# Unread products in TensorE's queue at the waits of a Macaron block

## The chip, the cores and the metric

The kernel runs on one core of one Trainium2 chip. The metric is the time of one execution on the device in microseconds (us). TensorE does matrix products and transposes; VectorE, ScalarE and GpSimd work beside it; SyncE issues most of the DMA transfers. In rows of the trace they are PE (PEld for its weight loads), DVE, ACT, POOL and SP. Each engine works its own queue in order, and engines wait for one another on semaphores.

## What is computed

A block of three layers on 2 sequences of 1024 tokens, 512 wide, each layer with a layer norm ahead and added to its input. The first and third are the same mixture of experts (8 routed experts, two per token, and one shared), added with weight one half; the middle one is a state-space (Mamba-2) layer with 64 heads.

```python
x = x + 0.5 * _L0_ffn_ref(_layernorm(x), router_w, wg, wu, wd, sg_w, ...)
x = x + _L0_attn_ref(_layernorm(x), W_in, conv_w, conv_b, dt_bias, A_log, ...)
x = x + 0.5 * _L0_ffn_ref(_layernorm(x), router_w, wg, wu, wd, sg_w, ...)

# _L0_ffn_ref
scores, top_idx = jax.lax.top_k(x @ router_w.T, 2)
h = silu(einsum('td,edi->eti', x, wg)) * einsum('td,edi->eti', x, wu)
y = einsum('eti,eid->etd', h, wd)            # weighted by the scores of the two picks
se = silu(x @ sg_w + sg_b) * (x @ su_w + su_b) @ sd_w + sd_b

# _L0_attn_ref (Mamba-2, chunks of 64)
z, xBC, dt = split(x @ W_in.T)
xBC = silu(conv4(xBC) + conv_b);  dt = softplus(dt + dt_bias)
y = chunked_scan(xBC, dt, -exp(A_log)) + D_param * x
out = rms_norm(y * silu(z)) * norm_w @ W_out.T
```

## The kernel before

The kernel is three phases, `ffn_phase("ffn1")`, `mamba_phase`, `ffn_phase("ffn2")`, with a barrier of all engines between them. In each phase the queue of every engine is written out by hand in program order; nothing reorders it. The activations `x` stay in on-chip memory as 16 tiles of 128 tokens (`x[:, t, :]`).

An expert phase has three parts for TensorE. The opening (`columns_l`, `score`, `log_columns`, `count`) transposes the 16 normalized tiles and computes the router's scores in four quarters; VectorE ranks them, and GpSimd scatters the token rows to slots in main memory. Then come 55 ticks, one per tile of 128 rows: tiles below `FIRST` (9) are half of the shared expert's, tiles from `FIRST` to `LAST` (48) are routed, loaded from the slots by SyncE into `xs`, and the last are the other shared ones. `tick(g)` does `inner(g)` (gate and up products, lines 897 to 901), `rows_h(g-1)` (line 909), `columns(g+2)` (four transposes, line 869, into the bank `p_tj`) and `outer(g-2)` (lines 934 to 939). So `columns(9)`, the first that needs a routed tile and the semaphore `s_xs`, is issued in tick 7. In the last part GpSimd gathers the results back.

The middle phase handles the two sequences one after the other (`k` = 0, 1). Each has a prologue and then a loop over groups of heads, two `slot`s per group. The prologue of TensorE is, in order: transposes of the normalized input (line 154, for `k` = 0), `dt_columns` (2023), transposes of `dt_t` (2132), `project_bc` (1959 to 1961), for `k` = 1 `mean_square` of the sequence before (2098), `project_x` for two column tiles (1959 to 1961), the cumulative sums (2148, 2150, 2154), transposes and products of B and C (2164, 2169), `project_z`, `rows` (2009) and the first `slot` (`recur`: 2042, 2046, 2051). VectorE's convolution steps (lines 1665, 1670), ScalarE's and GpSimd's work stand between them.

Of the kernel before, what the change touches and what calls it, by code (L numbers as in the profile page):

```python
# [17 lines left out]
P = 128  # L18
# [3 lines left out]
TPB = BLK // P  # L22
# [155 lines left out]
def ffn_phase(nc, phase, x, hidden, w, out, slots_in, slots_out, sem):  # L178
# [3 lines left out]
    E, _, I = w["wg"].shape  # L182
    IT = I // P
    T = x.shape[1]
# [13 lines left out]
    with ctx:  # L198
# [44 lines left out]
        p_gu, p_dn = ps("p_gu", [P, 2, 2 * I]), ps("p_dn", [P, 2, D])  # L243
# [3 lines left out]
        p_lg = ps("p_lg", [P, 2 * T * 2 * E])  # L247
# [15 lines left out]
        s_acc, s_y = sem("acc"), sem("y")  # L263
# [569 lines left out]
        def _(pe):  # L833
# [18 lines left out]
            def log_columns(q):  # L852
                pe.wait_ge(s_logrow, q + 1)
                for t in range(q * TPB, (q + 1) * TPB):
                    mm = pe.transpose(p_log[:, t, :, :].rearrange("p a e -> p (a e)"),
                                      log_rows[q % 2][:, t % TPB * P:(t % TPB + 1) * P], ident[0:2 * E, 0:2 * E])
                mm.then_inc(s_logcol, 1)

            def columns(g):
                if shared(g):  # L860
                    src = xn[:, tile_of(g), :]
                else:
                    j = g - FIRST
                    pe.wait_ge(s_xs[j % XS], 16 * (j // XS + 1))
                    src = xs[:, j % XS, :]
                if g > HALF:
                    pe.wait_ge(s_xglo, g - HALF)
                for k in range(KT):
                    mm = pe.transpose(p_tj[:, k, :], src[:, k * P:(k + 1) * P], ident[:, :])  # L869
                mm.then_inc(s_tj, 1)  # L870
# [80 lines left out]
            def count(half):  # L951
# [4 lines left out]
                pe.matmul(p_total[half].rearrange("p (e t) -> p e t", e=E), ones16[:, :], both, start=True,  # L956
                          stop=True).then_inc(s_counted, 1)

            pe.wait_ge(s_const, 2)
            for t in range(T):  # L960
                columns_l(t)
                if t == TPB + 2:
                    pe.wait_ge(s_const, 8)
                if t > TPB and t % TPB == 2:
                    score(t // TPB - 1)
                if t == HALF + 6:
                    pe.wait_ge(s_const, 16)
                    count(0)
                if t > TPB and t % TPB == 3:
                    log_columns(t // TPB - 1)  # L970
            pe.wait_ge(s_bias, 6)
            tick(0)
# [15 lines left out]
def mamba_phase(nc, phase, x, batches, w, spent):  # L988
# [7 lines left out]
    DI, _ = w["out_t"].shape  # L996
# [3 lines left out]
    T = x.shape[1] // batches  # L1000
# [5 lines left out]
    CPB = TPB  # L1006
# [8 lines left out]
    with ctx:  # L1015
# [938 lines left out]
        def _(pe):  # L1954
# [58 lines left out]
            def dt_columns(k, b):  # L2013

                pe.wait_ge(lns.s_lo, k * T + (b + 1) * TPB)
                if b == 0:
                    pe.wait_ge(s_split_z, k * (4 * G + 2) + 2)
                elif k > 0:
                    pe.wait_ge(s_y, k * UNITS * CPB)
                c = slice(b * BLK, (b + 1) * BLK)  # L2020
                for kk in range(KT):
                    for j, (a, ww) in enumerate([(xt_lo, in_hi), (xt_hi, in_lo), (xt_hi, in_hi)]):
                        mm = pe.matmul(p_dt_t[b], ww[:, CT, kk, 0:HEADS], a[:, kk, c],
                                       start=(kk == 0 and j == 0), stop=(kk == KT - 1 and j == 2))
                mm.then_inc(s_dtt, 1)
# [67 lines left out]
            def mean_square(k):  # L2093
# [5 lines left out]
                                   start=True, stop=True)  # L2099
                mm.then_inc(s_var, 1)  # L2100

            pe.wait_ge(s_const, 6)
            for k in range(batches):
                V0 = k * CONVS
# [9 lines left out]
                if k == 0:  # L2114
                    layer_norm_of(0)
                    lns.transposes(pe, k, range(TPB))
                    pe.wait_ge(s_small, SMALL)
                    for i in range(TAPS):
                        pe.transpose(p_taps[:, :, i], tap_rows.rearrange("j (p k) -> j p k", k=TAPS)[:, :, i],
                                     ident[0:CONV_TILES, 0:CONV_TILES])  # L2120
                    pe.transpose(p_bias, bias_rows, ident[0:CONV_TILES, 0:CONV_TILES])
                    pe.transpose(p_norm, norm_rows, ident[0:DI // P, 0:DI // P]).then_inc(s_turned, 1)
                    dt_columns(0, 0)
                    lns.transposes(pe, k, range(TPB, TPB + 2))
                    project_bc(0, 0)
                    lns.transposes(pe, k, range(TPB + 2, T))
                dt_columns(k, 1)
                if k > 0:
                    project_out(k - 1, G - 1, NB - 1, (0,))
# [8 lines left out]
                project_bc(0, 1)  # L2138
                if k > 0:
                    project_out(k - 1, G - 1, NB - 1, (2, 3))  # L2140
                for ct in range(CT):
                    project_bc(1, ct)
                if k > 0:
                    mean_square(k - 1)
                for ct in range(CT):
                    project_x(k, 0, 0, ct, first=True)
                pe.wait_ge(s_soft, k * SOFT_STEPS + SOFT_STEPS)
# [4 lines left out]
                for j, bank in enumerate((p_tr[0:HEADS, :], p_y_next[0:HEADS, :])):  # L2152
                    for t in range(4):
                        mm = pe.transpose(bank[:, t * P:(t + 1) * P], cum[:, 4 * j + t, :], ident[:, :])
                    mm.then_inc(s_cumt, 1)

                pe.wait_ge(s_vec, VECTORS)
                pe.wait_ge(s_xs, (V0 + NB) * CT)
                pe.wait_ge(s_clamp, (k + 1) * 2)
# [14 lines left out]
                pe.wait_ge(s_browc, (k + 1) * 2)  # L2174
                for j in range(2):
                    rows(k, 0, 0, j, first=True)
                slot(k, 0, 0, first=True)
                slot(k, 0, 1, second=k == 0)
                with pe.Fori(1, G - 1) as gi:
# [56 lines left out]
```

## Time and profile before

| | |
|---|---|
| time, median of 3 runs (lowest to highest) | 2554.06 us (2552.08 to 2556.68) |
| time of the profiled execution | 2553.27 us |
| its span, first to last instruction | 2551.5 us |
| mean granted TensorE clock | 0.959 |
| TensorE busy | 2306.7 us (90%) |
| VectorE busy | 1727.2 us (68%) |
| GpSimd busy | 1472.6 us (58%) |
| ScalarE busy | 1431.8 us (56%) |

Busy time is that of instructions on the engine; waits, branches and DMA issues are not in it. A granted clock of 1.00 is 2.4 GHz and 0.50 is 1.2 GHz, and the mean of 0.959 says that TensorE spent about 8% of the span at the lower level.

### The profile page before, as it was taken

What the parts mean: (1) busy time and instruction counts of PE and PEld (TensorE: products, weight loads), DVE (VectorE), ACT (ScalarE), POOL (GpSimd) and SP (SyncE); (2) the same over time, 40 slices, a digit from 0 to 9 for tenths busy, and PEclk for the clock granted to TensorE, in tenths of its full rate; (3) what the DMA queues carried; (4) which work ended last, traced back from release to release, by engine and by line L of the source; (5) the groups of instructions that cost most, each with busy time, mean ns of one, the idle gap of its engine ahead of it and who ended that gap; (6) DMA issues with size and microseconds to landing.
All of it is one profiled execution on the core that took longest, in us unless ns stands there. A gap on an engine that the chain in (4) does not pass through costs nothing. (4 is left out here: it accounts for less than half of the span.)

```text
span 2551.5 us, 44170 instructions
## 1 busy us (share of the span) xinstructions
PE 2306.7 (90%) x11910; PEld 1795.3 (70%) x11910; DVE 1727.2 (68%) x3568; ACT 1431.8 (56%) x2891; POOL 1472.6 (58%) x1306
## 2 busy tenths in 40 slices
PE   5899877899999999999878999999999998589987
PEld 3677655677777777777656777777777776367765
DVE  6422276687878787778867878787878786742225
ACT  5133324677767766776536767676767675513331
POOL 2866231666666666666416666666666664287623
PEclk9999988999999999999888999999999998799999
DMA  8665331343343334433204433443334331266535
GB/s 332 236 179 162 120 109 43 95 106 87 86 93 104 86 86 92 105 86 86 73 10 98 103 89 87 94 101 88 90 93 106 87 86 38 71 231 190 157 122 164
DMA packets 204906, 285.33 MB, mean 112 GB/s; under 512 B 16289, under 2 KB 148459, under 8 KB 204817
## 3 DMA queue, kind: packets, MB, share of 16 engines
q1 hardware_dynamic: 185936, 219.18, 32.2%
q0 software_dynamic: 18880, 65.02, 8.3%
q8 instruction: 48, 0.79, 0.1%
q14 instruction: 42, 0.34, 0.0%
HBM read 225.43 MB, written 58.72 MB: 111 GB/s over the span
## 5 line engine op out<-in xcount | busy, mean ns | idle before, releaser
L1297 POOL TENSOR_TENSOR mamba_mix<-mamba_mix,mamba_scores 128x512 f32<-128x512 f32 x256 | 330.5, 1291 | 279.9 <-ACT mamba_mix L1481 279.9
L1959 PE MATMUL mamba_p_proj<-mamba_xt_lo,mamba_in_hi 128*128 128x512 f32 x1056 | 465.5, 441 | 18.3 <-DVE mamba_bc L1670 11.7
L1960 PE MATMUL mamba_p_proj<-mamba_xt_hi,mamba_in_hi 128*128 128x512 f32 x1056 | 418.1, 396 | 0.0
L1961 PE MATMUL mamba_p_proj<-mamba_xt_hi,mamba_in_lo 128*128 128x512 f32 x1056 | 418.0, 396 | 0.0
L1477 ACT ACTIVATE mamba_mix<-mamba_cum_l,mamba_cum_g 128x128 f32<-128x128 f32 x1024 | 324.5, 390 | 0.1
L1665 DVE SCALAR_TENSOR_TENSOR mamba_xs<-mamba_p_proj,mamba_taps,mamba_xs 128x511 f32<-128x511 f32 (+2 forms) x384 | 285.6, 744 | 43.6 <-ACT mamba_xs L1411 34.6
L1291 POOL TENSOR_TENSOR mamba_xend<-mamba_xdt,mamba_to_end_g 128x512 f32<-128x512 f32 x128 | 160.5, 1254 | 214.1 <-DVE mamba_xdt L1723 214.1
L1696 DVE TENSOR_TENSOR mamba_total<-mamba_p_out,mamba_total 128x512 f32<-128x512 f32 x256 | 177.0, 692 | 147.5 <-PE mamba_p_out L1995 143.1
L654 DVE TENSOR_TENSOR ffn_h<-ffn_p_gu,ffn_sil 128x256 f32<-128x256 f32 x110 | 46.9, 426 | 312.8 <-ACT ffn_sil L539 293.4
L1959 PEld LDWEIGHTS mamba_p_proj<-mamba_xt_lo,mamba_in_hi 128*128 128x128 f32 x1056 | 202.5, 192 | 72.6 <-DVE mamba_bc L1670 12.3
L1961 PEld LDWEIGHTS mamba_p_proj<-mamba_xt_hi,mamba_in_lo 128*128 128x128 f32 x1056 | 201.3, 191 | 45.5
L1960 PEld LDWEIGHTS mamba_p_proj<-mamba_xt_hi,mamba_in_hi 128*128 128x128 f32 x1056 | 202.5, 192 | 40.4
L2042 PE MATMUL mamba_p_y<-mamba_bc,mamba_state 128*128 128x128 f32 x1024 | 171.4, 291 | 60.5 <-POOL mamba_mix L1297 32.4
L2042 PEld LDWEIGHTS mamba_p_y<-mamba_bc,mamba_state 128*128 128x128 f32 x1024 | 142.3, 194 | 113.5 <-issue 70.8
L539 ACT ACTIVATE ffn_sil<-ffn_p_gu 128x256 f32<-128x256 f32 x110 | 42.2, 384 | 318.4 <-PE ffn_p_gu L901 232.4
L1993 PE MATMUL mamba_p_out<-mamba_out_lo,mamba_g_hi 128*128 128x512 f32 x512 | 210.4, 411 | 8.5 <-issue 5.0
L1309 POOL TENSOR_TENSOR mamba_decayed<-mamba_state,mamba_exp_last_g 128x256 f32<-128x256 f32 x256 | 166.2, 649 | 88.5 <-DVE mamba_state L1746 88.4
L1442 ACT ACTIVATE mamba_g_hi<-mamba_zs,mamba_norm_w 128x512 fp32r<-128x512 f32 x128 | 92.3, 724 | 201.9 <-DVE mamba_zs L1684 195.3
L1994 PE MATMUL mamba_p_out<-mamba_out_hi,mamba_g_hi 128*128 128x512 f32 x512 | 203.9, 398 | 0.0
L1995 PE MATMUL mamba_p_out<-mamba_out_hi,mamba_g_lo 128*128 128x512 f32 x512 | 203.9, 398 | 0.0
L1282 POOL TENSOR_TENSOR mamba_square_sum<-mamba_square_sum,mamba_zs 128x512 f32<-128x512 f32 x128 | 168.9, 1319 | 27.9 <-ACT mamba_zs L1465 27.6
L2051 PE MATMUL mamba_p_st<-mamba_xend,mamba_b_rows 128*128 128x256 f32 x512 | 183.3, 440 | 0.0
(335 smaller groups left out, 5487.0 us busy)
## 6 DMA issues: line engine op xcount, KB each, us to landing
mamba_cum_l<-mamba_cum_rows SPq DMA_DIRECT2D x128, 512.0 KB, 6.1
mamba_rise<-mamba_exp_rows SPq DMA_DIRECT2D x256, 128.0 KB, 5.6
ffn_xs<-slots_in SPq DMA_DIRECT2D x78, 256.0 KB, 2.7
slots_out<-ffn_y SPq DMA_DIRECT2D x78, 256.0 KB
mamba_raw_x<-in_t SPq DMA_DIRECT2D x34, 512.0 KB, 7.4
mamba_raw_z<-in_t SPq DMA_DIRECT2D x32, 512.0 KB, 8.1
mamba_raw_out<-out_t SPq DMA_DIRECT2D x32, 512.0 KB, 3.7
slots_out<-ffn_xs SPq DMA_DIRECT2D x1, 9984.0 KB
```

The source lines that it names most:

```text
L1297: pool.tensor_tensor(mix[:, c % 2, :, :], mix[:, c % 2, :, :], scores[:, b * CPB + c, :].unsqueeze(1).broadcast_to([P, GH, P]), ALU.mult). ...
L1477: ins = act.activation(mix[:, c % 2, h, :], cum_l[:, c // 2, h, c % 2 * P:(c % 2 + 1) * P], ACT.Relu, bias=cum_g[:, b * CPB + c, h:h + 1], ...
L1665: dve.scalar_tensor_tensor(dst[:, i:BLK], p_proj[:, ct, 0:BLK - i], tap[:, 0, j:j + 1], dst[:, i:BLK], ALU.mult, ALU.add).then_inc(s_conv, 1)
L1696: dve.tensor_tensor(total[:, tile, :], p_out[:, t % 2, :], total[:, tile, :], ALU.add).then_inc(s_acc, 1)
L1959: pe.matmul(bank, in_hi[:, piece, kk, :], xt_lo[:, kk, c], start=(kk == 0), stop=False)
L1960: pe.matmul(bank, in_hi[:, piece, kk, :], xt_hi[:, kk, c], start=False, stop=False)
L1961: last = pe.matmul(bank, in_lo[:, piece, kk, :], xt_hi[:, kk, c], start=False, stop=(kk == KT - 1))
L1993: pe.matmul(p_out[:, t % 2, :], g_hi[:, ct, c], out_lo[:, ct, :], start=(ct == 0), stop=False)
L1994: pe.matmul(p_out[:, t % 2, :], g_hi[:, ct, c], out_hi[:, ct, :], start=False, stop=False)
L1995: last = pe.matmul(p_out[:, t % 2, :], g_lo[:, ct, c], out_hi[:, ct, :], start=False, stop=(ct == CT - 1))
L2042: pe.matmul(p_y[:, c % 2, 1, ct, :], state[:, 2 * ct:2 * ct + 2, :].rearrange("p h d -> p (h d)"), bc[:, 1, s:s + P], start=True, stop=True)
L2051: pe.matmul(p_st[:, 0:GC], b_rows[:, b * CPB + c, :], xend[:, c, :, :].rearrange("p h d -> p (h d)"), start=True, stop=True).then_inc(s_st, 1)
```

## The change

A helper `keep_busy(bank, n)` is added to the TensorE queues of `ffn_phase` and `mamba_phase`. It issues n products of 128x128 by 128x512 of the last tile of `x` into a bank that is free at that place; nothing reads them and they raise no semaphore. They number 8 at the first routed tile of each expert phase; 8, 3 and 4 in the opening of the second one (`hidden is None` holds only there); in the middle phase 7 at the start, then 1, 2, 4, 3, 2 in the prologue of the first sequence and 3, 6, 3, 2 in that of the second, 64 in all. One wait is added, on `s_y` ahead of the three.

```diff
--- before.py
+++ after.py
@@ -861,6 +861,8 @@
                     src = xn[:, tile_of(g), :]
                 else:
                     j = g - FIRST
+                    if j == 0:
+                        keep_busy(p_lg[:, :], 8)
                     pe.wait_ge(s_xs[j % XS], 16 * (j // XS + 1))
                     src = xs[:, j % XS, :]
                 if g > HALF:
@@ -956,6 +958,13 @@
                 pe.matmul(p_total[half].rearrange("p (e t) -> p e t", e=E), ones16[:, :], both, start=True,
                           stop=True).then_inc(s_counted, 1)
 
+            def keep_busy(bank, n):
+
+                for _ in range(n):
+                    pe.matmul(bank, x[:, T - 1, 0:P], x[:, T - 1, :], start=True, stop=True)
+
+            if hidden is None:
+                keep_busy(p_gu[:, 0, :], 8)
             pe.wait_ge(s_const, 2)
             for t in range(T):
                 columns_l(t)
@@ -967,6 +976,8 @@
                     pe.wait_ge(s_const, 16)
                     count(0)
                 if t > TPB and t % TPB == 3:
+                    if hidden is None and t // TPB < 3:
+                        keep_busy(p_gu[:, t // TPB % 2, :], t // TPB + 2)
                     log_columns(t // TPB - 1)
             pe.wait_ge(s_bias, 6)
             tick(0)
@@ -2099,6 +2110,12 @@
                                    start=True, stop=True)
                 mm.then_inc(s_var, 1)
 
+            def keep_busy(bank, n):
+
+                for _ in range(n):
+                    pe.matmul(bank, x[:, batches * T - 1, 0:P], x[:, batches * T - 1, :], start=True, stop=True)
+
+            keep_busy(p_out[:, 1, :], 7)
             pe.wait_ge(s_const, 6)
             for k in range(batches):
                 V0 = k * CONVS
@@ -2124,6 +2141,11 @@
                     lns.transposes(pe, k, range(TPB, TPB + 2))
                     project_bc(0, 0)
                     lns.transposes(pe, k, range(TPB + 2, T))
+                if k == 0:
+                    keep_busy(p_out[:, 1, :], 1)
+                else:
+                    pe.wait_ge(s_y, k * UNITS * CPB)
+                    keep_busy(p_y_next, 3)
                 dt_columns(k, 1)
                 if k > 0:
                     project_out(k - 1, G - 1, NB - 1, (0,))
@@ -2138,10 +2160,13 @@
                 project_bc(0, 1)
                 if k > 0:
                     project_out(k - 1, G - 1, NB - 1, (2, 3))
+                if k == 0:
+                    keep_busy(p_out[:, 1, :], 2)
                 for ct in range(CT):
                     project_bc(1, ct)
                 if k > 0:
                     mean_square(k - 1)
+                keep_busy(p_out[:, 1, :], 4 if k == 0 else 6)
                 for ct in range(CT):
                     project_x(k, 0, 0, ct, first=True)
                 pe.wait_ge(s_soft, k * SOFT_STEPS + SOFT_STEPS)
@@ -2154,6 +2179,7 @@
                         mm = pe.transpose(bank[:, t * P:(t + 1) * P], cum[:, 4 * j + t, :], ident[:, :])
                     mm.then_inc(s_cumt, 1)
 
+                keep_busy(p_out[:, 1, :], 3)
                 pe.wait_ge(s_vec, VECTORS)
                 pe.wait_ge(s_xs, (V0 + NB) * CT)
                 pe.wait_ge(s_clamp, (k + 1) * 2)
@@ -2174,6 +2200,7 @@
                 pe.wait_ge(s_browc, (k + 1) * 2)
                 for j in range(2):
                     rows(k, 0, 0, j, first=True)
+                keep_busy(p_y_flat, 2)
                 slot(k, 0, 0, first=True)
                 slot(k, 0, 1, second=k == 0)
                 with pe.Fori(1, G - 1) as gi:
```

TensorE's queue around the first routed tile, the same in both expert phases (`p_ht` and `p_dn` are banks of `rows_h` and `outer`, `xs` the routed tiles, line numbers move by 2). Before:

```order
L901 MATMUL ffn_p_gu<-ffn_in_hi,ffn_in_lo 128x512
L909 MATMUL ffn_p_ht<-ffn_ident,ffn_h 128x128 [waits ffn_hlo,ffn_h]
L909 MATMUL ffn_p_ht<-ffn_ident,ffn_h 128x128
L869 MATMUL ffn_p_tj<-ffn_ident,ffn_xs 128x128 [waits ffn_xglo,ffn_xs0]
L869 MATMUL ffn_p_tj<-ffn_ident,ffn_xs 128x128 x3
L934 MATMUL ffn_p_dn<-ffn_bias_out,ffn_ones 128x512 [waits ffn_acc,ffn_hlo,ffn_out]
```

After:

```order
L903 MATMUL ffn_p_gu<-ffn_in_hi,ffn_in_lo 128x512
L911 MATMUL ffn_p_ht<-ffn_ident,ffn_h 128x128 [waits ffn_hlo,ffn_h]
L911 MATMUL ffn_p_ht<-ffn_ident,ffn_h 128x128
L964 MATMUL ffn_p_lg<-x 128x512 x8
L871 MATMUL ffn_p_tj<-ffn_ident,ffn_xs 128x128 [waits ffn_xglo,ffn_xs0]
L871 MATMUL ffn_p_tj<-ffn_ident,ffn_xs 128x128 x3
L936 MATMUL ffn_p_dn<-ffn_bias_out,ffn_ones 128x512 [waits ffn_acc,ffn_hlo,ffn_out]
```

The eight products stand between the transposes of `h` and the first transposes that wait for `xs0`.

TensorE's queue from the barrier into the second expert phase (`p_tl` and `p_tj` are banks for transposes of the normalized tiles `xn`). Before:

```order
L1015 UNCONDITIONAL_BRANCH
L832 UNCONDITIONAL_BRANCH [waits barrier_Pool_Activation_PE_DVE_SP_release]
L839 MATMUL ffn_p_tl<-ffn_ident,ffn_xn 128x128 [waits ffn_xn,ffn_const]
L839 MATMUL ffn_p_tl<-ffn_ident,ffn_xn 128x128 x3
L839 MATMUL ffn_p_tj<-ffn_ident,ffn_xn 128x128 [waits ffn_xn]
```

After:

```order
L1026 UNCONDITIONAL_BRANCH
L832 UNCONDITIONAL_BRANCH [waits barrier_Pool_Activation_PE_DVE_SP_release]
L964 MATMUL ffn_p_gu<-x 128x512 x8
L839 MATMUL ffn_p_tl<-ffn_ident,ffn_xn 128x128 [waits ffn_xn,ffn_const]
L839 MATMUL ffn_p_tl<-ffn_ident,ffn_xn 128x128 x3
L839 MATMUL ffn_p_tj<-ffn_ident,ffn_xn 128x128 [waits ffn_xn]
```

The eight products stand behind the barrier and ahead of the wait for the constants and the first tile.

TensorE's queue at `project_x` of the second sequence, behind `mean_square` (the rows into `p_out`). Before:

```order
L2098 MATMUL mamba_p_out<-mamba_ones,mamba_square_sum 128x2 [waits mamba_acc,mamba_sqs]
L2098 MATMUL mamba_p_out<-mamba_ones,mamba_square_sum 128x2 x7
L1959 MATMUL mamba_p_proj<-mamba_xt_lo,mamba_in_hi 128x512 [waits mamba_split_x,mamba_conv]
L1960 MATMUL mamba_p_proj<-mamba_xt_hi,mamba_in_hi 128x512
L1961 MATMUL mamba_p_proj<-mamba_xt_hi,mamba_in_lo 128x512
```

After:

```order
L2109 MATMUL mamba_p_out<-mamba_ones,mamba_square_sum 128x2 [waits mamba_acc,mamba_sqs]
L2109 MATMUL mamba_p_out<-mamba_ones,mamba_square_sum 128x2 x7
L2116 MATMUL mamba_p_out<-x 128x512 x6
L1970 MATMUL mamba_p_proj<-mamba_xt_lo,mamba_in_hi 128x512 [waits mamba_split_x,mamba_conv]
L1971 MATMUL mamba_p_proj<-mamba_xt_hi,mamba_in_hi 128x512
L1972 MATMUL mamba_p_proj<-mamba_xt_hi,mamba_in_lo 128x512
```

The six products use the bank `p_out` between `mean_square` and the wait for the convolution.

## Rows read from the trace of the kernel before

**Rows 1.** Windows: start:end length, busy (instructions) PE PEld DVE ACT POOL, PEclk, DMA.

```profile
103.00:301.00 198.00, 194.87 (x939) 153.99 (x938) 57.89 (x118) 68.02 (x148) 123.21 (x77) 1.00 0.54 161
...
379.71:390.05 10.34, 8.91 (x31) 5.55 (x32) 6.69 (x14) 2.39 (x4) 2.39 (x2) 0.50 0.48 154
...
435.96:441.25 5.29, 5.29 (x25) 5.29 (x26) 0.69 (x1) 5.26 (x9) 0.00 (x0) 0.50 0.47 99
...
452.47 1.23 PE L2042 MATMUL mamba_p_y<-mamba_bc,mamba_state 128*128 128x128 f32 x4 [3.18 <-POOL mamba_mix L1297]
...
1285.03:1287.65 2.62, 2.62 (x7) 1.43 (x8) 0.00 (x0) 0.00 (x0) 0.00 (x0) 0.50 0.00 0
...
2185.10:2188.74 3.64, 3.64 (x16) 3.24 (x16) 2.92 (x12) 2.55 (x5) 0.72 (x6) 0.50 0.42 156
...
2273.00:2470.00 197.00, 192.17 (x917) 152.32 (x917) 57.24 (x118) 66.35 (x145) 125.22 (x79) 0.99 0.54 164
```

**Rows 2.** Timeline, TensorE: first work after waits: start, us, operation, [idle before <-releaser].

```profile
379.71 1.09 PE L154 MATMUL mamba_p_y<-mamba_ident,mamba_xs 128*128 128x128 f32 x4 [11.51 <-DVE mamba_xs L131]
...
397.65 0.44 PE L2023 MATMUL mamba_p_y<-mamba_xt_lo,mamba_in_hi 128*64 128x512 f32 x1 [2.05 <-DVE mamba_xt_lo L138]
...
435.96 1.09 PE L2164 MATMUL mamba_p_y<-mamba_ident,mamba_bc 128*128 128x128 f32 x4 [4.05 <-DVE mamba_to_end L1919]
...
452.47 0.80 PE L2042 MATMUL mamba_p_y<-mamba_bc,mamba_state 128*128 128x128 f32 x2 [3.18 <-POOL mamba_mix L1297]
...
1285.03 0.69 PE L2023 MATMUL mamba_p_y<-mamba_xt_lo,mamba_in_hi 128*64 128x512 f32 x1 [3.77 <-DVE mamba_xt_lo L138]
...
1315.95 0.80 PE L1959 MATMUL mamba_p_proj<-mamba_xt_lo,mamba_in_hi 128*128 128x512 f32 x1 [7.11 <-DVE mamba_bc L1670]
...
2185.10 1.09 PE L839 MATMUL ffn_p_tl<-ffn_ident,ffn_xn 128*128 128x128 f32 x4 [13.29 <-POOL ffn_ones L437]
...
2202.28 0.60 PE L855 MATMUL ffn_p_lg<-ffn_ident,ffn_h 16*128 16x16 f32 x4 [5.11 <-ACT ffn_h L522]
...
2213.97 0.61 PE L855 MATMUL ffn_p_lg<-ffn_ident,ffn_sil 16*128 16x16 f32 x4 [5.84 <-ACT ffn_sil L522]
```

**Rows 3.** Timeline and source view of line 2148, a 32-bit float product of 128x512.

```profile
428.11 1.02 PE L2148 MATMUL mamba_p_y<-mamba_scores,mamba_causal 128*128 128x512 f32 x2
...
L2148 PE MATMUL mamba_p_y<-mamba_scores,mamba_causal x4: 590/591/592, 428.1 to 1324.7; 128*128 128x512 f32 x4
```

**Rows 4.** Timeline, TensorE, first routed tile of the first expert phase.

```profile
103.03 0.75 PE L869 MATMUL ffn_p_tj<-ffn_ident,ffn_xs 128*128 128x128 f32 x4
```

**Rows 5.** Timeline, TensorE, first routed tile of the second expert phase.

```profile
2273.32 1.12 PE L869 MATMUL ffn_p_tj<-ffn_ident,ffn_xs 128*128 128x128 f32 x4 [0.67 <-DMA ffn_xs<-slots_in]
...
2277.22 0.58 PE L897 MATMUL ffn_p_gu<-ffn_bias_in,ffn_ones 128*128 128x512 f32 x1
...
2277.64 0.40 PE L899 MATMUL ffn_p_gu<-ffn_in_lo,ffn_xg_hi 128*128 128x512 f32 x1
```

**Rows 6.** Timeline, VectorE and TensorE, first `project_x` of the second batch.

```profile
1319.86 0.20 DVE L1670 SCALAR_TENSOR_TENSOR mamba_bc<-mamba_halo,mamba_taps,mamba_bc 128x3 f32<-128x3 f32 x1
...
1324.30 1.02 PE L2148 MATMUL mamba_p_y<-mamba_scores,mamba_causal 128*128 128x512 f32 x2
```

**Rows 7.** Tile view of `mamba_cum_l` in 430 to 450 us: durations, first and last start.

```profile
L1477 ACT ACTIVATE mamba_mix<-mamba_cum_l,mamba_cum_g x4: 388/391/392, 447.9 to 448.7; 128x128 f32<-128x128 f32 x4
...
L1179 SPq DMA_DIRECT2D mamba_cum_l<-mamba_cum_rows x2: 382/446/509, 441.8 to 442.2; - x2
...
DMA to landing us min/median/max: 5.2/6.8/8.5
```

**Rows 8.** Timeline, VectorE and ScalarE, start of the second expert phase.

```profile
2179.04 1.29 DVE L606 BATCH_NORM_STATS2 ffn_stat<-x 128x6 f32<-128x512 f32 x2 [0.32 <-PEq L1015]
...
2186.98 0.57 ACT L516 ACTIVATE ffn_in_hi<-ffn_p_tl 128x512 fp32r<-128x512 f32 x1
```

**Rows 9.** Timeline, VectorE, end of the first ranking in the second expert phase.

```profile
2219.76 0.43 DVE L718 TENSOR_TENSOR ffn_both<-ffn_pick 128x64 bf16<-128x64 f32 x1
```

## The prediction

> **What bounds the kernel now.** The first view is the busy time of each engine by stretch, with TensorE's granted clock [rows 1]. In the two long stretches in which the expert phases work through their routed token tiles, 103 to 301 us and 2273 to 2470 us, TensorE is busy 194.9 of 198 and 192.2 of 197 us at a clock of 1.00 and 0.99: there TensorE is the bound, and what is put into its queue moves the end. The other rows of the group are short passages in which it runs at 0.50, which is 1.2 GHz. The second view, the timeline of TensorE, shows what stands ahead of such passages: a wait for another engine [rows 2]. After the wait of 2.05 us (the first product behind it lasts 0.44 us) the clock was still full, after 3.18 us and longer it was half (first products of 0.69 and 0.80 us, four transposes in 1.09 us). So the trace supports that longer waits cost clock, and that work put into them could keep it. Whether that time reaches the end depends on what the next wait waits for, and each added product costs TensorE time of its own. Both have to be priced site by site.
>
> **The price of one added product.** It is 128x128 by 128x512 in 32-bit floats. The product of the same shape with the same type is line 2148: each product leaves two records of 0.59 us, the pair spans 1.02 us, so the second starts 0.43 us behind the first [rows 3], and a row of such products costs 2 x 0.43 = 0.86 us each. At half clock I take twice that, 1.72 us, an estimate from the rows of one product kind at both levels (0.40 us and 0.58 us long at 2277.64 and 2277.22, 0.42 us from start to start at half [rows 5]).
>
> **The two openings of the routed tiles.** The condition `j == 0` in `columns` holds once in each expert phase, and both get eight products. In the first phase TensorE reaches the transposes of the first routed tile at 103.03 us with no wait at all [rows 4]. Eight products at full clock put 8 x 0.86 = **6.9 us** in front of them, and the 198 us behind are TensorE-bound with 3 us of slack, so nothing absorbs it. Bounds: 6.9 less those 3 us, and 6.9.
> In the second phase the same transposes start at 2273.32 us after a wait of 0.67 us for the load of the tile [rows 5]: TensorE is free at 2272.65. The clock is half until 2277.64. In those 4.99 us 2.9 products are done, the other 5.1 take 4.4 us, so the transposes start at 2282.0 us, 8.7 us later. The work that ran at half from 2273.32 to 2277.64 (4.3 us) would now run at full and takes 2.2 us less. Net **+6.5 us**; bounds 6.5 less the 4.8 us that TensorE idles in its 197 us, and 8.7.
>
> **The start of the second expert phase.** Here TensorE waits 13.29 us, until 2185.10 [rows 2]. But most of it is the barrier between the phases: VectorE is released 0.32 us before 2179.04 [rows 8], at 2178.7, and TensorE cannot start its products earlier. It starts them at half clock. The passages of rows 1 show that after a wait the clock stays half for 2.6 us (1285.03 to 1287.65) to 5.8 us (452.47 to 458.25) of work; with 3.5 us, near the 3.64 of this place, two products run at half and six at full, and the row of eight ends at 2178.7 + 3.5 + 5.2 = 2187.4. The first four transposes then take about 0.6 us instead of 1.09 and are done at 2188.0; ScalarE read them at 2186.98 [rows 8], between its own steps, and would be **1.0 us** late. ScalarE and VectorE alternate here, so this passes on. Bounds: 0.5 us (the clock rises after 2.6 us) and, with the clock half all through, 2178.7 + 13.8 + 1.1 - 2187.0 = 6.6 us.
> The Trainium skill, "TensorE: Matmul & The Clock Gate", section "Part 4: PE-mode transpose", says that transposes do not count as work for the clock in the way products do, which would let the clock go back before the transposes end. By it these four would still take 1.1 us, and the sum would be 0.5 us higher. This trace has 16 of them at 0.50 in 3.64 us [rows 1], which neither shows nor excludes it.
> The three products ahead of the first log columns and the four ahead of the second (2.6 us in a wait of 5.11, 3.4 us in one of 5.84 [rows 2]) fit, and I count **0** for both. What TensorE gains between them only lengthens the second wait, which is for ScalarE; what it gains after it ends in `count(0)`, which needs VectorE's `ffn_both`, done at 2219.76 + 0.43 [rows 9]. Bounds: a product of delay, 0.9 us, if one starts late; a gain of as much.
>
> **The middle phase.** At its start seven products (6.0 us) fit into 11.51 us [rows 2]. What is left of that wait, 5.5 us, is longer than waits after which the clock was half, so I count **0**; bounds are half of the 8.9 us that TensorE works at 0.50 there [rows 1], a gain of 4.5 us, and a loss of 0.9 us. For the one product ahead of the second `dt_columns` nothing is to be had, as the clock was full (2.05 us). For the others of the first batch the time TensorE gains ends in its next wait, up to the one of 4.05 us at 435.96 [rows 2].
> There, three products (2.6 us) leave 1.5 us of idle time, and the clock should hold. TensorE then saves half of 5.29 us [rows 1], but the next ScalarE step at 447.9 also needs `cum_l`, whose load is issued at 441.8 and lands 5.2 us later, at 447.0 [rows 7]: the gain is **-0.9 us**, bounds 0 and -2.6. The two products in front of the first `slot` have a wait of 3.18 us. TensorE now comes to it some 1.7 us earlier than its releaser moves, so about 3 us stay idle; I count **-0.5 us** out of the 2.9 us that a full clock would save in 5.78 us [rows 1].
> Second batch: three products (2.6 us) in the wait of 3.77 us at 1285.03 leave 1.2 us, so 2.62 us at half become 1.3: **-1.3 us**. The wait that the edit adds ahead of them is for VectorE's reads of the bank, and the transposes behind them wait for the same. Six products (5.2 us) in 7.11 us at 1315.95 leave 1.9 us. The second half of `project_x` cannot start before VectorE's step at 1319.86 + 0.20, and its 12 products at 0.23 us (half of the start-to-start time at half clock, with its overhead) end at 1322.8 instead of 1324.30 [rows 6]: **-1.4 us**, bounds 0 and -1.5. The last two places of this batch repeat those of the first with a later wait; I count 0 within the same bounds.
>
> **Sum.** 6.9 + 6.5 + 1.0 - 0.9 - 0.5 - 1.3 - 1.4 = +10.3 us. From the profiled execution's 2553.27 us this gives 2563.6; that execution lies 0.8 us under the median of the three runs, 2554.06, against which I set the forecast: **2564.4 us**, 0.4% slower. A measurement of this kernel tells about 0.2% (5 us) from no change.
>
> **Rivals.**
> *The clock holds everywhere.* The Trainium skill, "TensorE: Matmul & The Clock Gate", section "Why this matters for your kernels", advises to leave no idle gap between bursts of products, since the clock drops after one; the waits of rows 2 agree. As a mechanism of this kernel: the products keep the clock full through the start of the middle phase (-4.5) and through the first `slot` (-2.9 instead of -0.5), and the second expert phase starts without delay. The sum is 6.9 + 6.5 - 0.9 - 2.9 - 1.3 - 1.4 - 4.5 = +2.4 us, **2556.5 us**, no measurable change. Against it stand the 5.5 and 3 us left idle. Chance 0.16.
> *The second expert phase starts at half clock throughout*, +6.6 instead of +1.0: **2570 us**. The 0.50 after the long wait speaks for a cold start, the rises within 5.8 us elsewhere against it. Chance 0.12.
> *The routed openings are free.* If the first tile's load landed 6.9 us after TensorE gets to it, the eight products would lie in that wait in both phases. With the clock held everywhere as well, the sum is 2.4 - 13.4 = -11 us, **2543 us**, faster. It decides from a wait of about 6 us on; the profile shows 0 and 0.67 us. Chance 0.07.
> *The products are cheaper or fewer than written*, half the price: 13.4 becomes 6.7 and the sum +3.6, **2557.7 us**, no measurable change. Two records per product of the same shape speak against it. Chance 0.05.
>
> **How the numbers follow.** The forecast has 0.60, with 2559.5 to 2568 as its own range. The range of 2556 to 2571 us takes in the two neighbours and leaves out the freed openings and a loss at all bounds. Slower by over 0.2%: nearly all of the forecast (0.58) and the cold start (0.12), 0.70. Within 0.2%: the clock held everywhere, the cheap products and the rest of the forecast, 0.23. Faster: 0.07.
>
> **What the profile after should show.** Eight products of two records each, 6.9 us, straight in front of the first routed tile at 103 us with no wait behind them, and again near 2273 us over 8 to 9 us; the routed stretches as long as before; the first transposes of the second expert phase 1 to 3 us late; the clock full behind the waits at 435.96, 1285.03 and 1315.95, half again in the start of the middle phase. It is wrong if TensorE idles for the tile behind the eight products, or if the tail of an expert phase takes back what its opening lost.

## The result and the profile after

| | before | after |
|---|---|---|
| time, median of 8 runs (lowest to highest) | 2554.34 us (2550.41 to 2556.68) | 2568.65 us (2565.48 to 2571.71) |
| ratio, 95% interval | | 1.0059 (1.0048 to 1.0070) |
| profiled execution, its clock | 2553.27 us, 0.959 | 2576.51 us, 0.968 |

The change makes the kernel 14.3 us slower (12 to 18 us by the interval), at a higher mean clock. The forecast was 2564.4 us, 10.3 us slower. The profiled execution after lies 7.9 us above the median of the eight timed runs and above all of them, so its long stretches are compared with care; the stretches around the added products are read from several kernels below.

The timeline of TensorE at the two openings of the routed tiles, after (start, us, operation; two records for each added product):

```profile
101.97 8.66 PE L964 MATMUL ffn_p_lg<-x 128*128 128x512 f32 x16
110.47 0.60 PE L871 MATMUL ffn_p_tj<-ffn_ident,ffn_xs 128*128 128x128 f32 x4
...
2292.45 7.03 PE L964 MATMUL ffn_p_lg<-x 128*128 128x512 f32 x16
2299.32 0.60 PE L871 MATMUL ffn_p_tj<-ffn_ident,ffn_xs 128*128 128x128 f32 x4
```

Against [rows 4] the first routed tile starts at 110.47 instead of 103.03 us. No wait stands behind the eight products in either phase: the tile had been there. In the second phase they take 2299.32 - 2292.45 = 6.87 us, 0.86 each, all at full clock. The transposes of the second routed tile there, before and then after:

```profile
2280.61 0.60 PE L869 MATMUL ffn_p_tj<-ffn_ident,ffn_xs 128*128 128x128 f32 x4
```

```profile
2304.57 0.60 PE L871 MATMUL ffn_p_tj<-ffn_ident,ffn_xs 128*128 128x128 f32 x4
```

Before, they start 2280.61 - 2273.32 = 7.29 us behind those of the first tile [rows 5], after the change 2304.57 - 2299.32 = 5.25 us behind them: the work between no longer runs in part at half clock, and 2.0 us come back.

The stretches after, in the columns of [rows 1]:

```profile
110.47:310.85 200.38, 195.82 (x940) 153.74 (x938) 57.47 (x117) 67.78 (x148) 117.00 (x74) 1.00 0.52 155
388.55:398.79 10.24, 8.74 (x31) 5.38 (x31) 6.56 (x14) 2.39 (x4) 2.28 (x2) 0.50 0.49 156
430.86:436.14 5.28, 5.28 (x12) 4.13 (x13) 5.25 (x11) 0.00 (x0) 0.00 (x0) 0.50 0.00 0
462.59:467.06 4.47, 4.47 (x19) 3.42 (x20) 1.36 (x4) 0.43 (x1) 4.24 (x5) 0.62 0.37 84
1296.92:1299.54 2.62, 2.62 (x12) 1.57 (x13) 0.00 (x0) 0.00 (x0) 0.00 (x0) 1.00 0.03 6
1326.60:1330.63 4.03, 4.03 (x11) 3.18 (x12) 4.03 (x9) 0.00 (x0) 0.00 (x0) 0.58 0.01 4
```

The routed stretch of the first phase stays TensorE-bound (195.8 of 200.4 us; before, 194.9 of 198). The start of the middle phase is at 0.50 again, `dt_columns` of the second sequence now runs at 1.00, its `project_x` (from 1326.60) only in part at full. Among the windows of [rows 1] the place of the first `slot` has a row of the timeline; the window of before, on which the prediction's 5.78 us rests, is this one:

```profile
452.47:458.25 5.78, 5.78 (x20) 4.50 (x21) 1.36 (x4) 0.44 (x1) 4.28 (x5) 0.50 0.44 109
```

The waits after, which answer to [rows 2] (from the start of the middle phase to the second sequence):

```profile
388.44 1.00 PE L154 MATMUL mamba_p_y<-mamba_ident,mamba_xs 128*128 128x128 f32 x4 [2.73 <-DVE mamba_xs L131]
...
430.86 0.79 PE L1970 MATMUL mamba_p_proj<-mamba_xt_lo,mamba_in_hi 128*128 128x512 f32 x1 [4.88 <-DVE mamba_bc L1681]
...
446.83 0.63 PE L2190 MATMUL mamba_p_y<-mamba_ident,mamba_bc 128*128 128x128 f32 x4 [1.47 <-DVE mamba_to_end L1930]
...
462.59 0.71 PE L2053 MATMUL mamba_p_y<-mamba_bc,mamba_state 128*128 128x128 f32 x4 [3.20 <-POOL mamba_mix L1308]
...
1296.92 0.45 PE L2034 MATMUL mamba_p_y<-mamba_xt_lo,mamba_in_hi 128*64 128x512 f32 x1 [1.19 <-DVE mamba_xt_lo L138]
...
1326.60 0.50 PE L1970 MATMUL mamba_p_proj<-mamba_xt_lo,mamba_in_hi 128*128 128x512 f32 x1 [1.86 <-DVE mamba_bc L1681]
```

Where 1.2 or 1.5 us stay idle, the work behind is at full clock (first product 0.45 us, four transposes 0.63). Behind 1.86 us it starts full (0.50) and falls for a while; behind 2.7 us or more the rows have it at half from the start (0.79, 1.00) or falling soon after (0.71 at 462.59, mean clock 0.62 over the next 4.47 us). The row at 430.86 is the surprise: a wait that four products were to fill still has 4.88 us in it.

To see where time comes and goes, the start of the same instruction is taken from the timelines of several kernels; each cell is its start less its start before, in us, one profiled execution each ("opening" has only the products at the routed tiles, "middle" only those of the middle phase):

| place | before | after | opening | middle |
|---|---|---|---|---|
| first routed tile, first phase | 103.03 | +7.4 | +7.0 | +0.1 |
| second `dt_columns`, first sequence | 397.65 | +8.8 | +7.4 | -1.4 |
| cumulative sums, first sequence (L2148) | 428.11 | +10.9 | +7.5 | +0.7 |
| first `slot`, first sequence | 452.47 | +10.1 | +7.5 | -0.1 |
| second `dt_columns`, second sequence | 1285.03 | +11.9 | +5.5 | -2.8 |
| cumulative sums, second sequence | 1324.30 | +9.5 | +5.0 | -5.3 |
| last `mean_square` | 2169.89 | +11.6 | +7.3 | -4.5 |
| first log columns, second phase | 2202.28 | +13.0 | +7.3 | -4.4 |
| first routed tile, second phase | 2273.32 | +26.0 | +14.6 | -4.5 |

Two kernels that are the same up to the second `dt_columns` of the first sequence still differ there by 2.7 us, so the differences from row to row say more than a cell. At the second routed tile of the second phase, 2.0 us less are left in the columns "after" and "opening" (+24.0 and +12.6), by the rows above.

The jump of 13.0 us at the last row after is more than the 6.9 us of products. The waits of TensorE from 2258 to 2300 us after, and from 2258 to 2280 us before, explain the rest (line waited for: us in total, times, longest):

```profile
PE ffn_p_ht L911 <- issue: 5.1, 1, 5.1
PE ffn_p_ht L911 <- DVE ffn_ht_lo L658: 5.0, 1, 5.0
PE ffn_p_gu L902 <- issue: 0.5, 1, 0.5
```

```profile
PE ffn_p_gu L900 <- issue: 2.1, 3, 1.0
PE ffn_p_gu L901 <- issue: 1.3, 2, 1.0
PE ffn_p_tj L869 <- DMA ffn_xs<-slots_in: 0.7, 1, 0.7
PE ffn_p_gu L899 <- issue: 0.5, 2, 0.3
PE ffn_p_ht L909 <- DVE ffn_ht_lo L658: 0.2, 1, 0.2
```

They are 10.6 us after and 4.8 us before. Half of those after and most of those before wait for nothing that the trace shows ("issue"), at a time when GpSimd still scatters rows to main memory; what causes them is not shown. In the kernel with the openings alone the same place has 3.2 us. Such waits differ from execution to execution: in kernels that add nothing between the first log columns and the first routed tile, the stretch takes from 70.9 to 76.5 us. So the 5.8 us between after and before need not come from the change, and they are most of the 7.9 us by which the execution after lies above the median.

### The profile page after: what moved, and what is told of

It is laid out like the page before. It is cut to its first block and busy times, and to the rows that moved or that the text cites. A ratio compares the mean times of both kernels' runs of the same rounds, so it can differ in the third digit from the quotient of the medians.

```text
span 2574.8 us, 44426 instructions
## 1 busy us (share of the span) xinstructions
PE 2349.1 (91%) x12038; PEld 1807.6 (70%) x12038; DVE 1728.9 (67%) x3568; ACT 1431.8 (56%) x2891; POOL 1470.5 (57%) x1306
## 5 line engine op out<-in xcount | busy, mean ns | idle before, releaser
L1970 PE MATMUL mamba_p_proj<-mamba_xt_lo,mamba_in_hi 128*128 128x512 f32 x1056 | 463.8, 439 | 13.4 <-DVE mamba_bc L1681 6.7
```

The costliest lines, as they stand in the source:

```text
L1970: pe.matmul(bank, in_hi[:, piece, kk, :], xt_lo[:, kk, c], start=(kk == 0), stop=False)
```

## The experiments

The experiments were measured in three groups, each together with the kernel before. Ratios are to the kernel before of the same group, with 95% intervals; us are the ratio's difference from 1 times the median of before in that group (2551 us in the first two groups, 2563 us in the third).

**Parts of the change.** Four kernels each keep some of the `keep_busy` calls.

Openings of the routed tiles alone, all other calls taken out:

```diff
-            if hidden is None:
-                keep_busy(p_gu[:, 0, :], 8)
...
-            keep_busy(p_out[:, 1, :], 7)
...
                     if j == 0:
                         keep_busy(p_lg[:, :], 8)
```

> Only the eight products ahead of the first routed tile of each expert phase, 16 in all. By the prediction's terms +6.9 and +6.5, so +13.4 us against the kernel before (ratio 1.0052). If the rest of the change gives nothing back, the whole loss of 14.3 us is here (1.0056). If the two openings were partly free and the loss came from stalls that longer code brings, about +8 us (1.003).

Measured: 1.0062 (1.0048 to 1.0075), +16 us (12 to 19). This is as much as the whole loss. Its timeline has the eight products in 7.75 us in the first phase and 7.54 in the second, a little of each at half clock:

```profile
102.29 7.91 PE L964 MATMUL ffn_p_lg<-x 128*128 128x512 f32 x16
110.04 0.60 PE L871 MATMUL ffn_p_tj<-ffn_ident,ffn_xs 128*128 128x128 f32 x4
...
2280.41 7.70 PE L964 MATMUL ffn_p_lg<-x 128*128 128x512 f32 x16
2287.95 0.60 PE L871 MATMUL ffn_p_tj<-ffn_ident,ffn_xs 128*128 128x128 f32 x4
...
2293.21 0.60 PE L871 MATMUL ffn_p_tj<-ffn_ident,ffn_xs 128*128 128x128 f32 x4
```

In the first phase the routed tiles come 7.0 us late. In the second the delay grows from 7.3 us to 14.6 us at the first tile, and is 2293.21 - 2280.61 = 12.6 us from the second tile on, so 5.3 us are left of it.

The openings alone again, with twice the products:

```diff
                     if j == 0:
-                        keep_busy(p_lg[:, :], 8)
+                        keep_busy(p_lg[:, :], 16)
```

> Only products ahead of the first routed tile of each expert phase, 16 each in place of 8. If each lies on the path at 0.86 us, twice the loss of the run with eight less what the half clock changes: +27 to +29 us against the kernel before (1.011). If part of the loss of eight is a fixed cost of having them there, +20 us (1.008).

Measured: 1.0110 (1.0094 to 1.0125), +28 us (24 to 32). In the trace the first routed tile is 14.4 us late in place of 7.0, and no wait stands behind the products in either phase. Each product costs its own time; a fixed part of some 7 us, which would have made it +20 us, is outside the interval, a small one is not.

The change without the openings:

```diff
                     j = g - FIRST
-                    if j == 0:
-                        keep_busy(p_lg[:, :], 8)
```

> The change without the 16 products ahead of the routed tiles, 48 in all. By the prediction's terms -4.1 (middle phase) and +1.0 (start of the second expert phase), so -3.1 us against the kernel before (0.9988). If the middle phase gives nothing back, +1 us (1.0004). If added products cost by stalls elsewhere, +4 us or more (1.0015).

Measured: 1.0009 (0.9995 to 1.0023), +2 us (-1 to +6). No gain is seen, where -3.1 us was expected; the interval does not reach that.

The middle phase alone, and the router's opening of the second expert phase alone (the same calls, taken out the other way round):

```diff
-                    if j == 0:
-                        keep_busy(p_lg[:, :], 8)
...
-            if hidden is None:
-                keep_busy(p_gu[:, 0, :], 8)
...
-                    if hidden is None and t // TPB < 3:
-                        keep_busy(p_gu[:, t // TPB % 2, :], t // TPB + 2)
```

> Only the 33 products of the middle phase. By the prediction's terms -4.1 us (0.9984). If each gain ends in the next wait, 0 us (1.0000). A loss of 1 us or more would say that a place of the middle phase costs time.

Measured: 0.9984 (0.9972 to 0.9996), -4 us (-7 to -1). It gains.

> Only the 15 products in the opening of the second expert phase (8 behind the barrier, 3 and 4 ahead of log columns). By the prediction's terms +1.0 us (1.0004); if the eight are done at half clock, up to +6.6 us (1.0026); if they bring the clock up for the router's products, -2 us (0.9992).

Measured: 1.0000 (0.9990 to 1.0011), 0 us (-3 to +3). It neither costs nor gains what can be told.

The parts add to 15.8 - 4.1 + 0 = +11.7 us. The middle phase and the router's opening together (the kernel without the routed openings) are 6 us slower than their sum, just more than the intervals leave open; a further kernel looked for the cause, the same but without the eight products behind the barrier:

```diff
-            if hidden is None:
-                keep_busy(p_gu[:, 0, :], 8)
```

> The change without the products ahead of the routed tiles and without the eight behind the barrier into the second expert phase: the middle phase as changed and the three and four ahead of the log columns. If the eight are what took the middle phase's gain back in the run without the routed openings, -4 us (0.9984); if the three and four did it, or the sum of the parts is only blurred by the spread of the runs, -1 to -4 us (0.999).

Measured: 0.9991 (0.9976 to 1.0007), -2 us (-6 to +2). It lies between the two, and its interval overlaps with both. Whether the eight products take something back beyond their 1.4 us (below) stays open.

**The first sequence's `project_x`.** In the kernel with the middle phase alone the cumulative sums come 2.1 us later, counted from the second `dt_columns` (+0.7 less -1.4 in the table), and 2.1 us later after the whole change. Three kernels asked why. Nine products in place of four:

```diff
-                keep_busy(p_out[:, 1, :], 4 if k == 0 else 6)
+                keep_busy(p_out[:, 1, :], 9 if k == 0 else 6)
```

> Only the products of the middle phase, with nine in place of four ahead of the first project_x of the first sequence. In the run with the middle phase alone the two products ahead of the B and C projections let TensorE reach this wait earlier, four products left 4.88 us of it idle, and the cumulative sums came 2.1 us later against the place before. If that wait is what costs, nine products (7.7 us) keep the clock and the cumulative sums come 1.5 to 2.5 us earlier than in that run, about -5.5 us against the kernel before (0.9978). If VectorE's convolution sets this place, no change against that run (0.9984).

Measured: 0.9975 (0.9966 to 0.9985), -6 us (-9 to -4), an interval that overlaps with that of four products. The trace tells them apart: the sums come 1.1 us later than before, counted the same way, not 2.1, so half of the loss was the clock. The other half is left.

Without the two products ahead of the B and C projections:

```diff
-                if k == 0:
-                    keep_busy(p_out[:, 1, :], 2)
                 for ct in range(CT):
                     project_bc(1, ct)
```

> Only the products of the middle phase, without the two ahead of the B and C projections of the first sequence. If it is these two that make the next wait too long for its four products, the projections run at half clock as before, the four fit, and the cumulative sums come 1.5 to 2.5 us earlier than in the run with the middle phase alone, about -5.5 us against the kernel before (0.9978). If not, no change against that run (0.9984), or the 2.7 us that the projections at full clock were worth are lost (0.9995).

Measured: 0.9989 (0.9979 to 0.9998), -3 us (-5 to -1). Here the theory fell. The projections ran at full clock without these two products, although the wait ahead of them was left at 3.08 us, behind which they had run at half before (the first product at 408.06 us lasted 0.80 us):

```profile
404.46 0.50 PE L1964 MATMUL mamba_p_proj<-mamba_xt_lo,mamba_in_hi 128*128 128x512 f32 x1 [3.08 <-DVE mamba_bc L1670]
```

So the same 4.88 us of idle rest were left in the next wait, and the sums came 2.0 us late.

With nine products at the start, nine here and four ahead of the first `slot` of each sequence:

```diff
-            keep_busy(p_out[:, 1, :], 7)
+            keep_busy(p_out[:, 1, :], 9)
...
-                keep_busy(p_out[:, 1, :], 4 if k == 0 else 6)
+                keep_busy(p_out[:, 1, :], 9 if k == 0 else 6)
...
-                keep_busy(p_y_flat, 2)
+                keep_busy(p_y_flat, 4)
```

> Only the products of the middle phase, with nine at its start, nine ahead of the first project_x of the first sequence and four ahead of the first slot of each sequence. If idle rest in a filled wait is what lets the clock fall, about 2 us from project_x and 1 to 2 us from each first slot come on top of the middle phase alone: -7 to -9 us against the kernel before (0.997). If another engine sets these places, -4 us (0.9984).

Measured: 0.9973 (0.9964 to 0.9982), -7 us (-9 to -5). From 398.21 to 451.84 us its clock is 1.00, and the sums are still 1.0 us late. So the rest of the loss is not TensorE's clock. The timeline of VectorE and GpSimd there, before and then in this kernel:

```profile
415.43 0.43 DVE L1888 TENSOR_SCALAR mamba_dt<-mamba_b_rows 128x512 f32<-128x512 f32 x1
415.90 0.69 DVE L1893 SCALAR_TENSOR_TENSOR mamba_dt<-mamba_dt,mamba_b_rows 128x512 f32<-128x512 f32 x1
...
418.00 3.01 POOL L1268 TENSOR_TENSOR mamba_in_lo<-mamba_raw_x,mamba_in_hi 128x512 fp32r<-128x512 f32 x2 [13.36 <-ACT mamba_in_hi L1510]
418.55 0.73 DVE L1670 SCALAR_TENSOR_TENSOR mamba_bc<-mamba_halo,mamba_taps,mamba_bc 128x2 f32<-128x2 f32 x1
...
420.46 0.56 DVE L1670 SCALAR_TENSOR_TENSOR mamba_bc<-mamba_halo,mamba_taps,mamba_bc 128x3 f32<-128x3 f32 x1
```

```profile
415.83 2.67 POOL L1273 TENSOR_TENSOR mamba_in_lo<-mamba_raw_x,mamba_in_hi 128x512 fp32r<-128x512 f32 x2 [10.63 <-ACT mamba_in_hi L1515]
416.00 1.38 DVE L1893 TENSOR_SCALAR mamba_dt<-mamba_b_rows 128x512 f32<-128x512 f32 x1
417.41 1.64 DVE L1898 SCALAR_TENSOR_TENSOR mamba_dt<-mamba_dt,mamba_b_rows 128x512 f32<-128x512 f32 x1
```

GpSimd's split of the x weights follows a ScalarE step that follows TensorE's projection. With the projection at full clock the split comes earlier against VectorE's work and lies beside two steps that then last 1.38 us instead of 0.43 and 1.64 us instead of 0.69; before, it lay beside halo steps that lasted 0.73 and 0.56 us in place of 0.20, which costs 0.9 us and not 1.9. The timeline shows no idle time of VectorE from there to the sums, so what it loses, the convolution and `project_x` lose. The test puts the split back without giving up the clock, by three products between the two projections:

```diff
                 for ct in range(CT):
+                    if k == 0 and ct == 1:
+                        keep_busy(p_out[:, 1, :], 3)
                     project_bc(1, ct)
...
-                keep_busy(p_out[:, 1, :], 9 if k == 0 else 6)
+                keep_busy(p_out[:, 1, :], 6)
```

> The run with nine, nine and four products in the middle phase, with three more products between the two B and C projections that end at the convolution of the first sequence, and six in place of nine behind them. With the clock full there, ScalarE's copy and GpSimd's split of the x weights come earlier, and in the trace VectorE's two steps beside that split lasted 1.38 and 1.64 us for two in place of 0.43 and 0.69 for one; VectorE was 1.03 us late from there on. If that overlap is the cause, the delayed second projection puts the split back, these steps take 0.43 and 0.69 us, and the cumulative sums come about 1 us earlier, counted from the second dt_columns (-1 us, within the noise of the time). If VectorE is late for another reason, the steps stay long and nothing moves.

Measured: 0.9970 (0.9955 to 0.9986), -8 us (-12 to -4). The time alone would not show it; the timeline does:

```profile
416.68 0.43 DVE L1893 TENSOR_SCALAR mamba_dt<-mamba_b_rows 128x512 f32<-128x512 f32 x1
417.14 0.69 DVE L1898 SCALAR_TENSOR_TENSOR mamba_dt<-mamba_dt,mamba_b_rows 128x512 f32<-128x512 f32 x1
...
419.12 3.02 POOL L1273 TENSOR_TENSOR mamba_in_lo<-mamba_raw_x,mamba_in_hi 128x512 fp32r<-128x512 f32 x2 [13.23 <-ACT mamba_in_hi L1515]
```

The split starts behind both steps, they take 0.43 and 0.69 us again, and the sums come 0.1 us earlier than before, counted from `dt_columns`. TensorE's clock is 1.00 over `project_x` in both kernels. That TensorE's speed made VectorE late through GpSimd is shown.

**The second `slot`.** In the kernel with nine, nine and four products TensorE waits 3.45 us before the second `slot` and the clock falls there. Three products more:

```diff
                 slot(k, 0, 0, first=True)
+                keep_busy(p_out[:, 1, :], 3)
                 slot(k, 0, 1, second=k == 0)
```

> The run with nine, nine and four products in the middle phase, with three more ahead of the second slot of each sequence, where TensorE waits 3.45 us for GpSimd and the clock falls. If TensorE sets the time behind it, half of the 3.4 to 6.8 us at half clock comes back in each sequence: -2 to -4 us more, ratio 0.996. If GpSimd sets the slots, no change against that run (0.9973).

Measured: 0.9960 (0.9944 to 0.9976), -10 us (-14 to -6). The first products of this slot and of the next, without and then with the three:

```profile
476.59 1.20 PE L2047 MATMUL mamba_p_y<-mamba_bc,mamba_state 128*128 128x128 f32 x4 [3.45 <-POOL mamba_mix L1302]
...
519.02 0.71 PE L2047 MATMUL mamba_p_y<-mamba_bc,mamba_state 128*128 128x128 f32 x4 [1.36 <-POOL mamba_mix L1302]
```

```profile
480.81 0.68 PE L2047 MATMUL mamba_p_y<-mamba_bc,mamba_state 128*128 128x128 f32 x4 [0.91 <-POOL mamba_mix L1302]
...
520.02 0.71 PE L2047 MATMUL mamba_p_y<-mamba_bc,mamba_state 128*128 128x128 f32 x4 [1.13 <-POOL mamba_mix L1302]
```

From this slot to the next it takes 520.02 - 480.81 = 39.2 us instead of 519.02 - 476.59 = 42.4, and the slot starts as far behind the first one as without the three products (23.4 us). That is the large end of the gain: in the twelve kernels here without the three products the same stretch takes 40.4 to 42.6 us, so they save 1.2 to 3.4 us. TensorE sets the time behind this wait. In the ratios the two intervals overlap.

Both edits of the last two kernels together:

```diff
+                    if k == 0 and ct == 1:
+                        keep_busy(p_out[:, 1, :], 3)
...
+                keep_busy(p_out[:, 1, :], 3)
                 slot(k, 0, 1, second=k == 0)
```

> The two edits above together. If both theories hold, -3 to -5 us against the run with nine, nine and four, ratio 0.9955; if neither, 0.9973.

Measured: 0.9951 (0.9931 to 0.9970), -13 us (-18 to -8). This kernel is faster than the one before, and by the ratios than the changed one. In its trace the same stretch takes 39.2 us again. Against nine, nine and four alone the intervals still overlap.

## Why the prediction was right or wrong

**The price of a product** (0.86 us) was right: 6.87 us for eight at full clock, and 32 of them where no wait stands cost 28 us (24 to 32).

**The two openings** were right in place and mechanism. The sum of 13.4 us lies in the measured +16 us (12 to 19). The first cost 7.0 to 7.4 us where 6.9 was written. The second was sized too high: the prediction let almost three of the eight products run at half clock, so that the transposes came 8.7 us late. In the kernel with the openings alone the eight took 7.54 us and the delay was 7.3 us; after the whole change they took 6.87 us, all at full clock. The gain behind them was there as forecast, 2.0 us for 2.2. The net in the trace with the openings alone is 5.3 us, not 6.5.

**The start of the second expert phase** was right. These rows after have the products behind the barrier and ScalarE's read of the first transposes:

```profile
2190.59 8.89 PE L964 MATMUL ffn_p_gu<-x 128*128 128x512 f32 x16 [7.24 <-PEq L1026]
...
2199.96 0.60 ACT L516 ACTIVATE ffn_in_hi<-ffn_p_tl 128x512 fp32r<-128x512 f32 x1 [1.34 <-PE ffn_p_tl L839]
```

The products take 2199.32 - 2190.59 = 8.7 us from the barrier, as forecast (2187.4 - 2178.7). ScalarE, which had not waited there [rows 8], now waits 1.34 us, and the first log columns come 13.0 - 11.6 = 1.4 us late; 1.0 was written. The second log columns are 13.0 us late as well, so the three and four products cost nothing, as counted. The transposes behind the eight products took 0.60 us for four, and the clock was 1.00 through all sixteen (1.91 us from 2199.32). The Trainium skill, "TensorE: Matmul & The Clock Gate", section "Part 4: PE-mode transpose", says that transposes do not count as work for the clock in the way products do. For these transposes of 32-bit floats the traces do not agree: the 0.5 us that were to be lost by it did not come, and before the change the clock rose behind such transposes alone. There sixteen of them ran at 0.50 [rows 1] behind the wait of 13.29 us, TensorE did nothing else, and the next four took 0.66 us, at full clock:

```profile
2190.25 0.66 PE L839 MATMUL ffn_p_tl<-ffn_ident,ffn_xn 128*128 128x128 f32 x4 [1.51 <-ACT ffn_xn L494]
```

**The middle phase** missed in one step: the prediction counted 0 for the products ahead of the B and C projections and `project_x` of the first sequence, since "the time TensorE gains ends in its next wait". The stretch became 2.1 us longer (2.0 us without the two products, where the projections ran at full clock as well). The gain did end in the next wait, but made it 8.5 us long for four products (3.4 us), so 4.88 us stayed idle and `project_x` ran longer at half clock than before (5.28 us from 430.86 at 0.50, against 3.1 us from 421.08): 1.1 us. And the work that TensorE released earlier took time from VectorE, 1.0 us. The other terms: start 0 (0 measured: +8.7 and +8.8 around it); first wait of B and C -0.9 (-0.8); first `slot` -0.5 (-1.2: the stretch to the second slot is 24.94 us, from 462.59 to 487.53, in place of 26.09); `dt_columns` and `project_x` of the second sequence together -2.7 (9.5 - 11.9 = -2.4). The clock was to be full behind the wait at 1315.95, and was not all the way (0.58 from 1326.60 to 1330.63). That cost almost nothing: in the kernel with the middle phase alone it was full there, and the difference is -2.5 us. VectorE sets this place, as the prediction had it. In all, the middle phase alone gained 4 us (1 to 7), which is the sum of -4.1. With 2.1 us lost where 0 was written, this agreement is in part luck: the places read here add to -2.3 us (+2.1 - 0.8 - 1.2 - 2.4), and no run shows where the rest of the 4 us, if it is real, was gained.

**The total** was 4 us low: 2568.65 us lies in the range of 2556 to 2571, just above the narrower 2559.5 to 2568. The missed step is 2.1 us of that; the second opening, about 1.2 us cheaper than written, goes the other way. The rest is within the spread of the runs, and no single cause was shown for it.

**The rivals.** The clock did not hold everywhere: 0.50 at the start of the middle phase and 2.7 us idle ahead of it. The openings were not free, and the products not cheaper. The second expert phase did not start at half clock throughout: eight products at 1.72 us are 13.8 us, and they took 8.7. The Trainium skill, "TensorE: Matmul & The Clock Gate", section "Why this matters for your kernels", advises to leave no idle gap between bursts of products, since the clock drops after one. The kernels with more products in the waits of the middle phase agree, as they gain 6 to 13 us where the middle phase as changed gained 4. But this is about waits, and a quarter of the products added here, 16 of 64, stood where there was none and made the loss.

## What to carry to other kernels

Work that keeps a clock up belongs into a wait that the profile shows, and its length is to be taken from that wait; in a stretch where the engine is the bound, each added product costs its full time. A filled wait moves the idle time to the next wait of the same engine, so the next ones have to be measured again and filled in turn. An engine that gets faster releases others sooner, and what these then run beside can cost back part of the gain.

## What the runs showed of the hardware

A VectorE step over 128x512 lasted 1.38 us instead of 0.43 while GpSimd's two tensor-tensor steps of that size ran, and was at 0.43 again when the two were apart. VectorE's halo steps on 128x2 and 128x3 elements, 0.20 us long, lasted up to 0.73 us beside the same steps. TensorE's clock rose behind sixteen transposes of 32-bit floats with nothing else on the engine: 0.50 from 2185.10 to 2188.74 us before, and full at 2190.25. The length of a wait alone does not say whether the clock falls. It held through 2.05 us before and, over the projections that followed, through 3.08 us in the kernel without the two products, where the same 3.08 us before had half clock behind them. Behind 1.86 us after the change it was at 1.2 GHz for part of the 4.03 us that followed, and behind 1.87 us at the same place in the kernel with the middle phase alone it was full throughout. Nor does the first product behind a wait settle it: behind 3.77 us in the kernel with the openings alone it lasted 0.45 us, at full clock, and the clock fell 1.5 us later. The state of the clock behind a wait has to be read in each trace, over all of the work that follows.
